# Attention: where the value bias is added, and which engine empties the values' bank

### What is the reference?

```python
q = heads(x @ Wq.T + bq)
k = heads(x @ Wk.T + bk)
v = heads(x @ Wv.T + bv)
g = jax.nn.sigmoid(heads(x @ Wg.T + bg))
q = jax.nn.elu(apply_rope(q)) + 1.0
k = jax.nn.elu(apply_rope(k)) + 1.0
def step(carry, inp):                 # over chunks of 64 tokens
    S, Z = carry
    qi, ki, vi, gi = inp
    S = S + jnp.einsum('bhtd,bhte->bhde', ki, vi)
    Z = Z + ki.sum(axis=2)
    num = jnp.einsum('bhtd,bhde->bhte', qi, S)
    den = jnp.einsum('bhtd,bhd->bht', qi, Z)[..., None] + 1e-06
    return ((S, Z), gi * num / den)
```

### Which lines change?

VectorE takes the values out of their bank and adds the bias, from a tile `bv_bc` that holds it in all 128 partitions (256 KB, loaded by ScalarE's queue with the other constants). TensorE's bias product of the value projection and ScalarE's copy `v_out` are left out. `values_out` stands in VectorE's order behind the first `rotated_sum` (and, in odd sections, `row_scale`), before `attT_lo`.

```diff
--- before.py
+++ after.py
@@ -45,7 +45,7 @@
 N_TILES = B * FT
 
 RING = 4
-CONSTS = 16 * 8
+CONSTS = 16 * 9
 LAST = (B - 1, TT - 1)
 LINKED = 5
 
@@ -335,7 +335,7 @@
         qw = before.take("qw", [P, TT, D], F16)
         scaled_x = before.take("scaled_x", [P, TT, D])
         top = before.take("top", [P, D])
-        before.at += 4 * D
+        bv_bc = before.take("bv_bc", [P, D])
         rows = before.take("rows", [P, 2, D])
         scaled_w = before.take("scaled_w", [P, TT, D])
         qxT = before.take("qxT", [P, KT, T], F16)
@@ -904,7 +904,8 @@
         def _(act):
             for dst, src in ((bias_part[:, :], a["bias_parts"]), (att[:, :], a["bias_rows"]),
                              (gate[:, :], a["bias_pick"]), (ident[:, :], a["ident"]), (mask[:, :], a["head_mask"]),
-                             (ropes[:, :, :, :], rope), (bo_bc[:, :], bo), (desc[:, :], a["descending"])):
+                             (ropes[:, :, :, :], rope), (bo_bc[:, :], bo),
+                             (bv_bc[:, :], a["bv"]), (desc[:, :], a["descending"])):
                 act.dma_start(dst, src).then_inc(consts_loaded, 16)
 
             def x_hi(b, t):
@@ -933,15 +934,6 @@
                     need(act, rot_a_ready, 2 * (tile_no(b, t) - 1) - (1 if item == PQ else 0))
                 act.activation(qk[:, bass.ts((PQ, PK).index(item), D)], ring[k][:, :], ACT.Copy)\
                     .then_inc(drained[k], 1)
-
-            def v_out(b, t):
-                k, _, done = slot(b, t, PV)
-                act.wait_ge(filled[k], done)
-                need(act, s_updated, 2 * (tile_no(b, t) - 1))
-                if t < 2:
-                    act.wait_ge(v_ones_ready, 2)
-                act.activation(v_ext[:, t % 2, :, 0:DK], ring[k][:, :].rearrange("p (h e) -> p h e", e=DK),
-                               ACT.Copy).then_inc(drained[k], 1)
 
             def gate_out(b, t):
 
@@ -1124,7 +1116,6 @@
             qk_out(0, 0, PQ)
             qk_out(0, 0, PK)
             weight_hi(3)
-            v_out(0, 0)
             exponential(0, 0)
             gate_out(0, 0)
             weight_hi(4)
@@ -1149,8 +1140,6 @@
                         transposed_out(b - 1, 0, 1)
                     if expert and odd_tile and more:
                         quantised(b - 1, which, 0)
-                    if more:
-                        v_out(*following(b, t))
                     if expert and odd_tile and more:
                         transposed_out(b - 1, which, 0)
                     if (b, t) == (B - 1, TT - 2):
@@ -1290,6 +1279,15 @@
                 need(dve, rot_a_ready, n)
                 dve.tensor_tensor(rot_a[:, half], rot_a[:, half], rot_b[:, half], ALU.add).then_inc(rotated, 1)
 
+            def values_out(b, t):
+                k, _, done = slot(b, t, PV)
+                dve.wait_ge(filled[k], done)
+                need(dve, s_updated, 2 * (tile_no(b, t) - 1))
+                if t < 2:
+                    dve.wait_ge(v_ones_ready, 2)
+                dve.tensor_tensor(v_ext[:, t % 2, :, 0:DK], ring[k][:, :].rearrange("p (h e) -> p h e", e=DK),
+                                  bv_bc[:, :].rearrange("p (h e) -> p h e", e=DK), ALU.add).then_inc(drained[k], 1)
+
             def features(b, t, i):
 
                 half = bass.ts(i, D)
@@ -1608,6 +1606,7 @@
 
             for i in range(2):
                 rotated_sum(0, 0, i)
+            values_out(0, 0)
             for i in range(2):
                 features(0, 0, i)
             weight_low(4)
@@ -1638,6 +1637,7 @@
                     row_scale(b - 1, which, 1)
                 if (b, t) == (B - 1, TT - 2):
                     x_low(0, 0)
+                values_out(*following(b, t))
                 if expert and t == 2:
                     linear_out(b - 1, 0)
                 attT_lo(b, t)
@@ -1795,15 +1795,15 @@
                     need(pe, xlo_ready, tile_no(b, t))
                 need(pe, drained[k], free)
                 first = tile_no(b, t) == 1
-                if not first:
+                if not first and item != PV:
                     pe.matmul(ring[k][:, :], pick[:, i, :], bias_hl[:, :], start=True, stop=False)
                 for c in range(KT):
                     if first:
                         pe.wait_ge(w_lo_ready, KT * i + c + 1)
                     last = matmul_split(pe, ring[k][:, :], xT_hi[:, t % 2, c, :], xT_lo[:, t % 2, c, :],
-                                        w_hi[i][:, c, :], w_lo[i][:, c, :], first and c == 0,
-                                        not first and c == KT - 1)
-                if first:
+                                        w_hi[i][:, c, :], w_lo[i][:, c, :], (first or item == PV) and c == 0,
+                                        (not first or item == PV) and c == KT - 1)
+                if first and item != PV:
                     pe.wait_ge(bias_ready, 2)
                     last = pe.matmul(ring[k][:, :], pick[:, i, :], bias_hl[:, :], start=False, stop=True)
                 last.then_inc(filled[k], 1)
@@ -2235,6 +2235,7 @@
         xT=np.ascontiguousarray(x.T), x=x,
         wT=np.stack([inputs[f"L0_attn_W{c}"][rows_of[c]].T for c in "qkvgo"]),
         bias_rows=bias_rows, bias_parts=bias_parts, bias_pick=bias_pick.reshape(P, 4 * P),
+        bv=np.ascontiguousarray(np.broadcast_to(inputs["L0_attn_bv"], (P, D))),
         bo=np.ascontiguousarray(np.broadcast_to(inputs["L0_attn_bo"], (P, D))),
         w1=np.ascontiguousarray(inputs["fside_BxS2xS2_0"].reshape(B * D, D)),
         w2=np.ascontiguousarray(inputs["ctx_1024"].reshape(B * D, D // 2)),
```

### What does the profiler show before the change?

How to read it: one execution, slowest core, us unless ns; L and a number is a source line. 1 busy time by engine, 2 the same in 40 slices (tenths; PEclk the granted TensorE clock), 3 DMA queues, 4 the chain that set the end, 5 groups by cost and what they waited for, 6 DMA issues and landing times.

```text
span 1058.1 us, 13235 instructions
## 1 busy us (share of the span) xinstructions
PE 975.3 (92%) x4864; PEld 784.5 (74%) x4864; DVE 720.3 (68%) x1049; ACT 415.6 (39%) x654; POOL 476.9 (45%) x296
## 2 busy tenths in 40 slices
PE   4799999988997998788999999999999999999995
PEld 3677777667766777666887788888777788788884
DVE  4656775878577768777558677576786757677655
ACT  4432345534543463444514333234244433333320
POOL 3233252455244425565335545264455536455540
PEclk9999999999999999998999999999999999999998
DMA  9422100120013021432222233323222422223201
GB/s 327 149 71 90 50 31 12 60 90 30 11 51 129 20 75 51 169 111 82 75 85 78 76 114 115 115 75 105 104 71 82 156 73 75 75 75 115 75 13 40
DMA packets 44494, 89.99 MB, mean 85 GB/s; under 512 B 3088, under 2 KB 14224, under 8 KB 44432
## 3 DMA queue, kind: packets, MB, share of 16 engines
q1 hardware_dynamic: 35888, 84.44, 22.9%
q10 hardware_dynamic: 8544, 4.73, 1.5%
HBM read 79.72 MB, written 9.44 MB: 84 GB/s over the span
## 4 chain that ended last, share of the span: by engine, by line
PE 53%; POOL 13%; issue 13%; DVE 12%; ACT 7%; DMA 2%; SPq 0%; ACTq 0%; POOLq 0%; DVEq 0%
PE ring L221 7%; PE ring L223 7%; PE ring L222 7%; PE s_ps L221 6%; PE s_ps L222 6%; PE s_ps L223 6%; PE s_ps L1960 4%; POOL scaled_x L778 2%; POOL hid L794 2%; POOL scaled_w L770 2%; PE ring L1918 1%; PE s_ps L1828 1%; POOL xT_lo L740 1%; POOL up_lo L782 1%; DVE swish L1555 1%
## 5 line engine op out<-in xcount | busy, mean ns | idle before, releaser
L782 POOL TENSOR_TENSOR up_lo<-up_raw,up_hi 128x1280 fp32r<-128x1280 f32 x44 | 132.7, 3016 | 92.9 <-ACT up_hi L1037 92.9
L794 POOL TENSOR_TENSOR hid<-hid 128x512 f32<-128x512 f32 x44 | 58.0, 1318 | 202.3 <-DVE hid L1561 202.3
L1103 ACT ACTIVATE swish<-s_ps 128x512 f32<-128x512 f32 x88 | 51.9, 590 | 236.2 <-PE s_ps L1960 235.5
L221 PE MATMUL ring<-w_hi,xT_hi 128*128 128x512 f32 x256 | 104.1, 407 | 11.5 <-DVE w_lo L1256 11.5
L1555 DVE TENSOR_TENSOR swish<-swish,weightT_odd 128x512 f32<-128x512 f32 x44 | 53.3, 1211 | 84.2 <-ACT swish L1103 84.2
L1555 DVE TENSOR_TENSOR swish<-swish,weightT_even 128x512 f32<-128x512 f32 x44 | 52.2, 1187 | 78.1 <-ACT swish L1103 77.9
L222 PE MATMUL ring<-w_hi,xT_lo 128*128 128x512 f32 x256 | 103.3, 403 | 0.0
L223 PE MATMUL ring<-w_lo,xT_hi 128*128 128x512 f32 x256 | 102.9, 402 | 0.0
L787 POOL TENSOR_TENSOR down_lo<-down_raw,down_hi 128x640 fp32r<-128x640 f32 x44 | 80.7, 1833 | 6.8 <-ACT down_hi L1046 6.8
L740 POOL TENSOR_TENSOR xT_lo<-xT_raw,xT_hi 128x512 fp32r<-128x512 f32 x16 | 20.3, 1272 | 133.3 <-ACT xT_hi L915 133.3
L221 PE MATMUL ring<-down_hi,sum_hi 128*128 128x512 f32 x176 | 70.2, 399 | 0.8 <-DVE x_odd L1592 0.7
(11 more groups left out here) (264 smaller groups left out, 2527.7 us busy)
## 6 DMA issues: line engine op xcount, KB each, us to landing
up_raw<-in_stream_up SPq DMA_DIRECT2D x44, 640.0 KB, 4.2
down_raw<-in_stream_down SPq DMA_DIRECT2D x44, 320.0 KB, 3.0
x_tok<-in_x SPq DMA_DIRECT2D x4, 1024.0 KB, 5.7
w_raw<-in_w SPq DMA_DIRECT2D x4, 1024.0 KB, 5.3
scaled_w<-in_w1T SPq DMA_DIRECT2D x4, 1024.0 KB, 5.4
x_scratch<-scaled_x SPq DMA_DIRECT2D x8, 512.0 KB, 4.4
xT_raw<-in_xT ACTq DMA_DIRECT2D x14, 256.0 KB, 2.8
x_even<-x_scratch SPq DMA_DIRECT2D x3, 1024.0 KB, 7.2
```

What stands on the lines that cost most here:

```text
L221: pe.matmul(out, lhs_hi, rhs_hi, start=start, stop=False)
L782: pool.tensor_tensor(up_lo[:, n % 2, :], up_raw[:, n % 2, :], up_hi[:, n % 2, :].bitcast(F32), ALU.subtract).then_inc(up_lo_ready, 1)
L794: pool.tensor_tensor(hid[:, 2, :], hid[:, 0, :], hid[:, 1, :], ALU.add).then_inc(sum_ready, 1)
L1103: act.activation(swish[:, choice, :], h_ps[0][:, :], ACT.Silu).then_inc(swish_ready, 1)
```

### What were the times without the change?

| | us |
|---|---|
| median of 3 runs | 1062.32 (1059.98 to 1064.63) |
| the profiled execution, its own time | 1059.95 |
| its span in the profile | 1058.1 |
| TensorE (PE) busy | 975.3 (92%) |
| VectorE (DVE) busy | 720.3 (68%) |
| ScalarE (ACT) busy | 415.6 (39%) |
| GpSimd (POOL) busy | 476.9 (45%) |
| within 100 to 150 us: PE, DVE, ACT, POOL busy | 46.67, 39.55, 16.07, 24.16 |
| within 150 to 200 us: PE, DVE, ACT, POOL busy | 48.79, 33.68, 27.07, 16.99 |

### Faster or slower?

Run time went up by 0.66%.

The changed kernel takes 1069.63 us (median of 6 runs, 1067.38 to 1072.18) against 1062.11 us for the kernel before beside it: ratio 1.0066, interval 1.0048 to 1.0084. It is slower by about 7 us. The profiled execution took 1068.57 us, with a span of 1066.7 us.

A forecast was written before the change was run, and what follows sets the result against it. No one engine was taken to bound every attention section; feed-forward only shifts. Terms: -2.3 (bias products) - 0.8 (ScalarE's copy) + 3.5 (add) + 0.5 (load) = +0.9 us on 1062.3, so 1063.2 us, range 1059.5 to 1066.5 us.

The forecast's parts named there:

- The value of the bias product, 0.23 us: Value projection in attention: each of 16 bias products left out saves 0.23 us where TensorE carries the chain of waits.
- count of ten sections: Four sections of batch 0, second and third of later batches: TensorE carries the chain there, saving 2.3 us in all.
- The length of the add: On VectorE, one 128x512 add out of a bank per tile, 0.69 us by its nearest rows.
- the add fits into the idle time ahead of att_lo in the second sections (1.19 us): Second sections of later batches: VectorE idles 1.19 us before att_lo, so the add lengthens nothing.
- 0.8 us of gain: Three second sections: ScalarE loses a 0.60 us copy VectorE's idle time waited behind, 0.25 us gained in each.
- Third sections: Third sections of later batches: counted among the ten that save 0.23 us each, with no cost for the add.
- the add lengthens the chain by 0.7 us in the first and fourth sections: Three first, two fourth sections of later batches: no idle time before att_lo, so the add costs 3.5 us in all.
- Batch 0: Four sections of batch 0: the add fits into VectorE's 1.23 us of idle time and costs nothing.
- at most 97% of the time: Attention stage, about 30 to 425 us: TensorE is busy 80 to 97% of the time.
- The load of the spread bias: Busy first 28 us: 256 KB more to load takes 0.7 us, of which 0.5 us is counted.

The follow-up runs named there:

- banks swapped: The changed kernel with the values and the expert's first transposed tile swapped in bank order, second sections of batches 1 to 3: 1066.67 us, ratio 1.0036 to the kernel before.

### Why was the prediction wrong?

The forecast was 1063.2 us, no change, with a range up to 1066.5 us; measured were 1069.6 us, 0.66% more than the kernel before. A section is the work on one tile of 128 tokens, four to a batch. The main cause of the loss is that VectorE empties the values' bank too late in the second sections of batches 1 to 3, and TensorE, which wants the same bank for the gate's projection, waits for it: 1.55, 1.49 and 1.76 us in the trace of the changed kernel. With the add in those three sections alone (and no bias product for the values) the kernel took 1065.9 us, against 1059.0 us with the add in batch 0 alone. These three adds cost 6.8 us by the ratios, of the 10.5 us that the add costs as a whole, and TensorE's waits for the bank are 5.3 us of them; the lost bias product gives 3.5 us back, which leaves the 7 us measured. With the full change kept and only the gate given another bank, the waits were gone and 3.2 us came back, uncertain by about 2.5 us.

- **The value of the bias product, 0.23 us, was right, and its count of ten sections is not refuted.** The prediction took 2.3 us for it. With the product alone left out the kernel took 1058.9 us, ratio 0.9967, which is 3.5 us (2.2 to 4.9), or 15 products. A section of batch 0 became 0.22 us shorter; the fourth section of batch 1 did not become shorter at all, as the prediction had it.
- **The length of the add was right.** Forecast 0.69 us, measured 0.688 us.
- **That the add fits into the idle time ahead of att_lo in the second sections (1.19 us) is the step that failed.** The prediction put the add there at nothing and even counted 0.8 us of gain; it cost 2.3 us in each of the three. The idle time stands in front of att_lo, the low part of the attention output that VectorE makes next, and the add did fit between `row_scale`, the expert's reduction, and att_lo. But the prediction asked only what VectorE would do later because of the add. It did not ask who waits for the bank that the add empties. ScalarE had begun to empty it at 152.06 us, the moment it was full. On VectorE the add stands behind `row_scale`, 2.27 us of reduction and two small operations, and started at 155.05 us in the changed kernel; of this delay 1.1 us are the shift of the whole section. The gate's projection, which follows four items later in a ring of four banks, began 1.8 us later by that (3.07 us after TensorE was through with issuing the values instead of 1.27 us). The two halves had to be read from the code together: the order of the ring, and the place of the add in VectorE's queue. The 0.8 us of gain from ScalarE's lost copy no run isolates.
- **Third sections stood in the sum with no price for the add, without a reason, and that of batch 3 does not hide it.** With the add in them alone the kernel took 1064.3 us, 4.7 us more by the ratios than with the add in batch 0 alone. At an undisturbed clock the third section of batch 3 took 29.29 us instead of 27.8 us, 1.5 us more, and 1.4 us of that is the same cause, a wait of TensorE for the values' bank. The third sections of batches 1 and 2 did hide it (25.55 and 25.56 us with the add, 25.57 and 25.56 us without). The rest goes with a lower granted clock (0.973 against 0.977 over the timed runs, 0.90 against 0.91 from 400 to 520 us in the profiles); why the clock falls more there no run shows.
- **That the add lengthens the chain by 0.7 us in the first and fourth sections, 3.5 us for five, had the mechanism right and the size too high.** The waits for att_lo that it foresaw are in the trace of the changed kernel (0.55, 0.87, 0.55 and 0.51 us, 2.5 us in all, in four of the five sections). Sections at an undisturbed clock show about 0.5 us for a fourth and 0.3 us for a first section, an estimate of about 2 us for the five. With the gate on another bank two of the waits were left, 1.1 us; giving these copies back to ScalarE took 1 us off the time (ratio 1.0036 to 1.0026), with overlapping intervals.
- **Batch 0 was right.** With the add there alone the kernel took 1059.0 us, ratio 0.9969, against 0.9967 with the add nowhere: five adds are hidden there. (TensorE was busy without a gap in these sections, 50 of 50 us from 50 to 100 us, and not at most 97% of the time as the prediction had it.)
- **The load of the spread bias, priced at 0.5 us, costs nothing that can be measured:** added alone to the kernel before it gave a ratio of 0.9994 (0.9982 to 1.0006).

The single costs by whole runs (6.8, 4.7 and about 1 us) make 12.5 us where the add as a whole costs 10.5 us. Each of these numbers is uncertain by 1.5 to 2 us, and the 4.7 us are 3 us more than the third sections show at an undisturbed clock. Added up from sections at an undisturbed clock, the add costs 9 to 10.5 us, which leaves no large part of the loss without a place. In the second sections the waits for the bank explain 1.8 of the 2.3 us each; the rest is open.

The Trainium skill says in "PSUM — Partial Sum Buffer", in its summary of rules for kernel authors: "Evacuate promptly — 2 MiB is tight". The advice held in this case, but what was short here were the four banks of the ring and not the 2 MiB: the bank stood full from about 152.9 to 155.05 us in the changed kernel, and TensorE stood still for 1.55 us for it.

### What carries over to other kernels?

When a copy out of a bank is moved to another engine, its length is the smaller half of the price. Ask when the new engine comes to it, by what stands ahead of it in that engine's order and what that work waits for in turn, and who wants the bank next. Write down the sequence of the ring with its banks around the change, with how long the items in between take. In the second sections TensorE wanted the bank back 1.27 us after the values, with only short transpositions in between, and each add cost 2.3 us. In batch 0 the whole gate projection and the output product lie in between (the next user comes 6.2 us later, at 93.37 us after 87.14 us), and the adds cost nothing. Where the time is short, the copy belongs on the engine that is idle when the bank is full, even if it costs TensorE one product more: here the product was worth 3.5 us and the move cost 10.5 us. Idle time ahead of a neighbour is room for the add, but it is not proof that the add comes in time.

### What was not expected of the hardware?

TensorE's granted clock falls from its upper (2.4 GHz) to its lower level (1.2 GHz) for short stretches in every profile, and these are part of the scatter of the times. A product's step is 0.43 us there instead of 0.23 us (139.34 to 141.48 us in the kernel before). From the last q transposition to the end, the same work took the following times, against the granted clock in 400 to 520 us.

| kernel | granted clock, 400 to 520 us | last q transposition to the end, us |
|---|---|---|
| before | 0.94 | 666.0 |
| the change | 0.94 | 665.9 |
| bias product alone left out | 0.93 | 667.2 |
| banks swapped | 0.91 | 667.6 |
| add in third sections | 0.90 | 669.3 |
| add alone, product kept | 0.89 | 670.3 |

What TensorE did before these falls is in part the same in all of them: a wait of 3.8 us for att_lo in the last section and one of 3.7 us for the expert's transposed weights about 20 us later stand in the profiles of every kernel here. In the kernel before these waits end at 407.85 and 427.97 us, and the granted clock was 0.57 in 408 to 412 and 0.60 in 428 to 432 us. So a stage that no change touches took up to 4 us more in one profile than in another.

That is not shown to come from the changes, as one and the same kernel scatters as much. Of the 74 runs of the kernel before that were timed beside the experiments, the 11 with a granted clock of 0.978 or more over the whole span took 1057.6 to 1062.1 us, and the 8 with 0.967 to 0.970 took 1064.5 to 1067.1 us. The change itself shows nothing of this in its stretch to the end; its loss is in the sections.
